# DLRM tower: three of seven steps cast their squares to the high part on ScalarE instead of VectorE

### What does this kernel compute?

```python
# e: 39 embedding rows of 16 numbers for each of 2048 samples, (2048, 39, 16)
x0 = h = e
for W in (W0, W1):                       # two layers of a compressed interaction network
    h = einsum('bfd,bqd,hfq->bhd', x0, h, W)   # W0: 128 x 39 x 39, W1: 128 x 39 x 128
    outs.append(h)
z = sum(concatenate(outs, axis=1), axis=2)     # (2048, 256)
h = concatenate([z, dense_ctx], axis=1)        # (2048, 272)
h = maximum(h @ W_top1 + b_top1, 0)
h = maximum(h @ W_top2 + b_top2, 0)
y = h @ W_top3                                 # (2048, 1)
```

### What does the change do?

In the steps whose number modulo 7 is 1, 3 or 5 (six of a tile's fourteen), the cast of `Z` to `ZH` is issued on ScalarE, right after the second square of the step, and counted by a semaphore of its own. VectorE leaves these casts out and waits for that semaphore before it subtracts.

```diff
+ACT_HIGH = (1, 3, 5)
...
+        def acted(g):
+
+            return len(ACT_HIGH) * (g // 7) + sum(s < g % 7 for s in ACT_HIGH)
...
+            def high(g):
+                act.wait_ge(z_done, uses(g + 1))
+                ring_free(act, g)
+                A(ZH[:, slots(g), :], Z[:, zslots(g), :], ACT.Copy).then_inc(zha_done, 1)
...
                     if n < NT and h % 14 != 1:
                         square(STEPS * n + h // 2, h % 2)
+                    if n < NT and h % 14 // 2 in ACT_HIGH and h % 2 == 1:
+                        high(STEPS * n + h // 2)
...
             def low(g):
-                dve.wait_ge(zh_done, g + 1)
+                if g % 7 in ACT_HIGH:
+                    dve.wait_ge(zha_done, acted(g + 1))
+                else:
+                    dve.wait_ge(zh_done, g + 1 - acted(g + 1))
...
-                    if h % 2 == 0 and n < NT:
+                    if h % 2 == 0 and n < NT and g % 7 not in ACT_HIGH:
                         high(g)
```

More of the change, by code:

```diff
@@ L208, in dlrm @@
         sums_filled, z_done = sem("sums_filled"), sem("z_done")
-        zh_done, zl_done, z_used = sem("zh_done"), sem("zl_done"), sem("z_used")
+        zh_done, zha_done = sem("zh_done"), sem("zh_done_by_act")
+        zl_done, z_used = sem("zl_done"), sem("z_used")
         h_drained = sem("h_drained")
```

### What does the profiler show before the change?

How to read it: one execution, slowest core, us unless ns; L and a number is a source line. 1 busy time by engine, 2 the same in 40 slices (tenths; PEclk the granted TensorE clock), 3 DMA queues, 4 the chain that set the end, 5 groups by cost and what they waited for, 6 DMA issues and landing times.

```text
span 911.6 us, 15345 instructions
## 1 busy us (share of the span) xinstructions
PE 807.3 (89%) x5710; PEld 650.6 (71%) x5710; DVE 584.0 (64%) x887; ACT 524.8 (58%) x1025; POOL 558.4 (61%) x500
## 2 busy tenths in 40 slices
PE   0175698999999999999999999999999999998997
PEld 0142477878787868787868787878787878877674
DVE  3465775777777776767676868585867676654212
ACT  3143655666657575747575757575756666645533
POOL 6777787777777777778777778777777200000000
PEclk9669798999999999999999999999999999999999
DMA  9201111011111111111111111111110100020000
GB/s 267 79 7 21 29 23 42 14 40 23 30 34 30 33 29 37 29 37 29 38 26 39 24 42 22 44 20 46 18 48 16 23 8 22 8 55 1 24 1 0
DMA packets 37622, 30.97 MB, mean 34 GB/s; under 512 B 17350, under 2 KB 34246, under 8 KB 37420
## 3 DMA queue, kind: packets, MB, share of 16 engines
q1 hardware_dynamic: 21676, 25.90, 9.9%
q0 software_dynamic: 15872, 4.09, 4.2%
HBM read 19.43 MB, written 0.01 MB: 21 GB/s over the span
## 4 chain that ended last, share of the span: by engine, by line
PE 58%; POOL 11%; DVE 9%; issue 6%; ACT 6%; SPq 5%; DMA 3%; ACTq 0%; DVEq 0%
PE side_b L757 13%; POOL X L347 11%; PE acc L713 7%; PE acc L714 6%; PE acc L715 6%; SPq L299 5%; PE ring L694 5%; DMA XB<-X 3%; DVE ZL L543 2%; ACT Z L362 2%; DVE OH L569 2%; PE side_a L751 2%; DVE ZH L535 2%; PE side_c L729 2%; PE side_c L721 2%
## 5 line engine op out<-in xcount | busy, mean ns | idle before, releaser
L347 POOL DMA_INDIRECT X<-tbl,idx x496 | 558.2, 1125 | 154.0 <-issue 150.9
L362 ACT ACTIVATE Z<-ring 128x512 f32<-128x512 f32 (+1 forms) x416 | 248.1, 598 | 107.5 <-PE ring L694 49.2
L535 DVE CAST ZH<-Z 128x1024 fp32r<-128x1024 f32 x192 | 135.0, 703 | 183.1 <-ACT Z L362 182.9
L543 DVE TENSOR_TENSOR ZL<-Z,ZH 128x1024 fp32r<-128x1024 f32 x192 | 233.6, 1217 | 1.4
L713 PE MATMUL acc<-ZH,W0H 128*128 128x512 f32 x384 | 222.5, 579 | 10.2 <-DVE ZL L543 10.1
L757 PEld LDWEIGHTS side_b<-G,W 128*128 128x128 f32 x1248 | 153.0, 192 | 8.2 <-issue 0.9
L694 PE MATMUL ring<-XT,SEL 117*128 117x512 bf16 x384 | 155.8, 408 | 0.0
L757 PE MATMUL side_b<-G,W 128*128 128x128 f32 x1248 | 154.0, 275 | 0.0
L714 PE MATMUL acc<-ZL,W0H 128*128 128x512 f32 x384 | 152.4, 397 | 0.0
L715 PE MATMUL acc<-ZH,W0L 128*128 128x512 f32 x384 | 152.4, 397 | 0.0
L713 PEld LDWEIGHTS acc<-ZH,W0H 128*128 128x128 f32 x384 | 76.2, 198 | 22.4 <-DVE ZL L543 19.3
(11 more groups left out here) (118 smaller groups left out, 1048.7 us busy)
## 6 DMA issues: line engine op xcount, KB each, us to landing
XB<-X SPq DMA_DIRECT2D x512, 20.0 KB
idxb<-sids SPq DMA_DIRECT2D x16, 512.0 KB
X<-tbl,idx POOLq DMA_INDIRECT x496, 5.5
W<-w1t SPq DMA_DIRECT2D x1, 2496.0 KB, 14.8
G<-sel SPq DMA_DIRECT2D x1, 526.5 KB
G<-w0a SPq DMA_DIRECT2D x1, 512.0 KB, 8.4
G<-w0b SPq DMA_DIRECT2D x1, 512.0 KB, 10.8
ZT<-wt SPq DMA_DIRECT2D x1, 512.0 KB, 11.3
```

The costliest lines, as they stand in the source:

```text
L347: nc.gpsimd.indirect_dma_start(out=X[:, t % 2, f * D:(f + 1) * D], out_offset=None, in_=tables[f], in_offset=bass.IndirectOffsetOnAxis(ap= ...
L362: A(Z[0:rows, zslots(g).start + k, :], ring[u % BANKS][0:rows, :], ACT.Square).then_inc(z_done, 1)
L535: nc.vector.tensor_copy(ZH[:, slots(g), :], Z[:, zslots(g), :]).then_inc(zh_done, 1)
L543: TT(ZL[:, slots(g), :], Z[:, zslots(g), :], ZH[:, slots(g), :].bitcast(F32), ALU.subtract).then_inc(zl_done, 1)
```

### How long did it take before?

| | |
|---|---|
| median of 3 runs | 914.03 us (912.1 to 917.09) |
| profiled execution, its time | 913.4 us |
| profiled execution, span | 911.6 us |
| busy: TensorE / VectorE / ScalarE / GpSimd | 807.3 / 584.0 / 524.8 / 558.4 us |
| TensorE busy, 0 to 50 us, 50 to 100, 100 to 150 | 6.98, 29.71, 42.82 us |
| gathers on the chain that ended last | without a break to 136 us, 0.94 to 1.93 us each |
| TensorE's waits for the third part of the next input | 40.0 us in 16, the longest 17.4 us |
| period of a tile, by its transposes on the chain (193.06, 240.53, 287.99 us) | 47.5 us |

### Faster or slower?

The kernel now needs 2.2% more time.

The changed kernel takes 934.05 us, the median of four runs (933.26 to 934.59), where the kernel before took 913.14 us beside it (912.1 to 917.09). The ratio is 1.022 with a 95% interval of 1.0187 to 1.0253: slower by about 20 us (20.9 between the medians). One of 15 executions of the kernel before in the first series of experiments took 4071.8 us and enters no ratio.

A forecast was written before the change was run, and what follows sets the result against it. The prediction took TensorE to bound the kernel once the first gathers are in. It summed 914 - 4 (quicker gathers) + 12 (13 tiles x 0.9 us of longer waits) = 922 us, with a range of 907 to 934 us.

The forecast's parts named there:

- TensorE bounds, and VectorE's saved time is worth little: From 400 to 500 us TensorE is busy 95.9%; the 67 us of casts leave VectorE off the path nearly everywhere.
- The price of a cast on ScalarE: Each of 96 casts priced at 1.02 us, adding 98 us to ScalarE, which rises to about 75% busy.
- The wait at the turn of the next tile's input: Once per tile, step 10's cast stands on ScalarE ahead of the input chain; TensorE's wait grows 0.75 to 1.0 us.
- The copies out of the transposes in step 12: In step 12, the moved cast beside these copies adds 0 to 0.5 us more wait per tile.
- In most steps nothing shows: In most steps ScalarE has room and TensorE runs two steps behind, so the moved casts cost no time.
- Four us won from quicker gathers: Until 135 us gathers set the pace and stretch while VectorE works; fewer casts should stretch fewer, about 4 us won.
- The sum: Whole kernel: 914 us, minus 4 for gathers, plus 12 for waits over some 13 tiles, gives 922 us.

### Why was the prediction right on the direction and wrong on the size?

**Main cause, measured.** The change cost 20 us because the casts take ScalarE's time where that engine has next to none to spare, and the cast of step 12 above all. Step 12 is the last but one of a tile's fourteen. There TensorE needs two of ScalarE's results soon, the second copy out of the transposes, for which the next tile's first selection waits, and the last copy of the outer products. With the cast of step 12 alone on ScalarE, 16 casts of the 96, the kernel took 925.5 us against 915.1; with all but step 12 it took 923.7 against 934.05 with all. Both say 10.4 us, half of the loss, and the last half step of a tile became 0.71 us longer at fourteen tile ends (14 x 0.71 = 9.9). A copy of the same size on ScalarE, read by nobody, with all casts still on VectorE, made the kernel slower by 16 us (931.6 against 915.6) and the period of a tile by 1.26 us; with the change it grew by 1.39, from 47.41 to 48.80 us.

**TensorE bounds, and VectorE's saved time is worth little.** Right. With the moved casts left out altogether the kernel took 912.3 us against 915.6, and the period of a tile did not shrink (47.48 and 47.41 us). The Trainium skill's page "Perfetto Trace Analysis", section "Optimizing Scalar/DVE Operations", has offloading to ScalarE as an option when VectorE is saturated; here VectorE was busy 71% of the steady stretch, and the runs agree that unloading it was no gain.

**The price of a cast on ScalarE.** Right as a duration: 1.02 us forecast from the copy of 1024 columns, 1059 ns measured. ScalarE's busy time rose by less than the 98 us forecast, by 83.9 us (524.8 to 608.7), and to 72% of the steady stretch in place of about 75%, as its instructions overlap.

**The wait at the turn of the next tile's input, 0.75 to 1.0 us more per tile.** Here TensorE's transposes wait for the third part, which VectorE makes behind ScalarE's work. This term was too large. The half step with that wait grew by 0.27 us, and taking step 10 back to VectorE as well as step 12 won 2.7 us (923.7 to 921.0), 0.11 to 0.18 us per tile. The mistake was to call ScalarE nearly without a gap there. Its instructions overlap, so rows that touch still hide waits: from the square ahead of step 10's cast to its second part of the input ScalarE took 2.41 us before (424.67 to 427.08) and 2.68 after (429.88 to 432.56). The cast's own pitch is about 0.96 us, so 0.7 us of it fell into waits for TensorE's one-hot sums and for VectorE's remainder that the rows hardly show.

**The copies out of the transposes in step 12, 0 to 0.5 us more per tile.** This term was too small, and it is the main cause: 0.71 us at each of fourteen tile ends, beyond the range of the term. Between the two copies ScalarE needed 2.97 us before, 0.16 us of them shown as idle, and 3.78 us after. The slack was smaller here than at the turn, the other way round from the forecast. Moving the second copy ahead of a square did not help: the last half step became 0.48 us shorter and the next 0.47 us longer.

**In most steps nothing shows, as ScalarE has room and TensorE runs two steps behind.** Failed. With only steps 1, 3, 5 and 8 moved the kernel took 921.0 us against 915.6, and the period was 0.53 us longer. Two half steps carry most of it.

The second half of step 9 is 0.23 us longer behind step 8's cast: TensorE waits there for a copy of the outer products. It was just as long with the unused copy (0.93 us in place of 0.69).

The first half of step 4 is 0.20 us longer (2.23 to 2.43), as TensorE waits for the low part of step 2. VectorE makes both parts of that step in either kernel, so no late high part of ScalarE's is the reason. VectorE's own instructions between the two took longer while GpSimd gathered: 2.51 us from the cast to the subtraction, against 2.32 before. In tile 14, where the gathers had ended by then, it was 2.25 us in both kernels, and the half step 2.17 us in both. With the moved casts left out altogether the half step was longer too, by 0.10 us. So it goes with the gathers and with what VectorE does beside them; how the one lengthens the other was not tested.

**Four us won from quicker gathers, as VectorE casts less.** The gathers that set the pace did become quicker, but not for that reason, and they won half as much. Up to 135 us a gather took 1106 ns on average in place of 1134, the first three tiles' gathers ended at 133.9 us in place of 137.0, and tile 2 started 1.9 us earlier. With the unused copy, all casts on VectorE, they ended at 134.1 us and tile 2 started 1.5 us earlier. So VectorE's saved casts do not explain it; what does is open.

**The sum.** 922 us forecast, with 907 to 934 us around it; measured 934.05. The two terms at the tile's end were put at 0.75 to 1.0 and 0 to 0.5 us, and the sum took 0.9 for both, where their middles make 1.1. They measured 0.27 and 0.71, together 0.98 us. That 13 x 0.9 = 12 us came close to 13 x 0.98 = 12.7 us is luck: one term was three times too large and the other beyond its range, and the two errors cancelled. What made the forecast too low are three other terms. The rest of a tile, where nothing was to show, cost 1.39 - 0.98 = 0.41 us, 5.3 us over 13 tiles. The gathers gave 1.9 us and not 4. And 3.4 us lie behind the last selection, where no moved cast runs and the forecast had no term.

Those 3.4 us are TensorE's clock. It stood at its lower level (1.2 GHz in place of 2.4) for 10.2 us of that end, and for 3.4 us before the change. In all eight profiles the length of the end goes with this time: 101.9 and 102.5 us with 3.4 us at the lower level (the kernel before, and the one with the casts left out), 103.8 us with 6.8 (all but step 12), 104.8 to 105.2 us with 10.2 (the other five). Every kernel with work added on ScalarE is among those with more, but each has one profile, so whether the change brings that or chance does is not settled.

### What carries over to other kernels?

What work costs on an engine that is busy 60% on average was decided here by the engine's tightest stretches, not by the average. Before such a move, measure, from start to start, how long it takes between two results that the bound engine needs, and subtract its own pitches (the time from the start of one instruction to the start of the next when nothing is waited for); what is left is the room. One sixth of the moved casts made half of the loss, so moves like this one are to be tried place by place, starting far from such a pair of results. Where the queue as a whole was late, changing the order in it only moved the wait to the next result.

A forecast that adds up several waits has to be compared wait by wait: two wrong terms can make a right total.

### What did the runs show of the hardware that was not expected?

- On ScalarE the pitch is shorter than the duration: a square is followed after 0.48 us and listed with 0.59, the 1024-column cast is followed after 0.96 us and listed with 1.06. Rows added up exceed the time that the engine is taken: the 96 casts are listed with 101.7 us, and ScalarE's busy time rose by 83.9.
- GpSimd's gathers, over the whole kernel, got longer with the change: 1125 ns on average before, 1181 after. With step 12's cast alone moved it was 1182 ns, with all but step 12 moved 1168, and with the second copy ahead of the square 1184. With the unused copy it was 1123, with the casts left out 1134, and without steps 10 and 12 1131. So it was long in the four kernels in which ScalarE and not VectorE makes the cast of step 10 or of step 12, and short in the others. Why is open; past the first three tiles the gathers are ahead of their use, so their own length did not reach the time.
- VectorE's instructions took longer beside gathers. With the same instructions in between, its cast and subtraction of step 2 stood 2.32 us apart before, 2.51 after, and 2.25 in both once the gathers had ended. TensorE waited for that subtraction in every tile.
- In the end of the kernel 6.8 us more at the lower clock level made it 3.4 us longer.
